# Reordered seams of a two-layer attention kernel: tail logits, mixing products, kernel 3, values

## The diff under test

- Opening: VectorE makes the ternary weights ahead of its last copy of embedded tokens; the constant ones are written in the opening.
- First stage, last four steps: of the two pairs of first logits of a step, one pair (and its maxima) now stands earlier than before, the other later, between the two halves of the landmark logits. The mixing products come one step later and in two halves between them.
- Middle, batch 0: all kernel 3 logits go to the eight banks first, then their exponentials, with the values behind each group; kernel 1's logits and exponentials follow in banks that have come free.
- Last stage: VectorE adds the residual ahead of splitting the maxima; TensorE makes the seventh logits ahead of the values of the third group.

```diff
@@ opening, VectorE
+                    dve.memset(ones[:], 1.0)
...
-                    for n in range(4, NTILE // 4, 2):
-                        embedded(n)
-
+                    embedded(4)
                     dve.wait_ge(hsum_ready, 1)
...
                     dve.tensor_tensor(wt[:], wt[:], neg, ALU.subtract)
+                    embedded(6)
@@ first stage, VectorE
-                    dve.memset(ones[:], 1.0).then_inc(start_done, 1)
...
+                        first_maxima(b, 0)
                         if has(b - 1):
...
-                        if TAIL <= b < NB:
-                            for n in range((b - TAIL) * 2, (b - TAIL) * 2 + 2):
...
+                        first_maxima(b, 1)
@@ first stage, TensorE
+                        if TAIL <= b < NB:
+                            first_logits((b - TAIL) * 2)
                         if has(b - 1):
...
+                        mixing(b, 0)
+                        logits(b + 1, 0)
                         if TAIL <= b < NB:
-                            for n in range((b - TAIL) * 2, (b - TAIL) * 2 + 2):
-                                first_logits(n)
-                        logits(b + 1, 0)
+                            first_logits((b - TAIL) * 2 + 1)
+                        mixing(b, 1)
                         logits(b + 1, 1)
-                        if b in (TAIL - 1, TAIL):
-                            mixing_weights(b - TAIL + 1)
-                        if b == TAIL + 1:
-                            mixed_weights()
@@ middle, ScalarE, first()
                         for g in range(G):
-                            exponentials3(0, g, J * (g % 2))
-                            exponentials1(0, 0, g, J * (g % 2))
-                        copy_y3T(0)
+                            act.wait_ge(t3_ps, g + 1)
+                            act.activation(four(p3, g), bank(2 * g, 2), ACT.Exp, scale=2.0).then_inc(e3_done, 1)
+                        for n, (g, base) in enumerate(FIRST1):
+                            act.wait_ge(st_ps, n + 1)
+                            act.activation(four(p1[0], g), bank(base, 2), ACT.Exp, scale=2.0).then_inc(e1_done, 1)
+                            if n == 0:
+                                copy_y3T(0)
@@ middle, TensorE, first()
                         for g in range(G):
-                            transposed_logits(0, g, False, J * (g % 2))
-                        kernel3_values(0)
+                            first_transposed3(g)
+                        pe.wait_ge(e3_done, 1)
+                        values_group(0, 0)
+                        for n in range(1, G):
+                            pe.wait_ge(e3_done, n + 1)
+                            first_transposed1(*FIRST1[n - 1])
+                            last = values_group(0, n)
+                        last.then_inc(y3T_ps, 1)
+                        pe.wait_ge(e1_done, 1)
+                        first_transposed1(*FIRST1[3])
                         values_to_landmarks(0)
@@ last stage, VectorE
-                        maxima_parts(b + 1, 0)
                         if has(b - 2):
                             dve.wait_ge(bias_done, b - 1)
                             dve.wait_ge(four_ps, b - 1)
                             dve.tensor_tensor(res[:], res[:], bank(0).rearrange("p (t d) -> p t d", t=NT),
                                               ALU.add).then_inc(res_done, 1)
+                        maxima_parts(b + 1, 0)
                         maxima(b + 1, 4)
@@ last stage, TensorE
                         transposed_logits(b, 6)
+                        logits(b + 1, 6)
                         weighted_values(b, 2)
-                        logits(b + 1, 6)
                         transposed_logits(b, 7)
```

More of the change, by code:

```diff
@@ L122, in build @@
         opening = ExitStack()
+        ones = sb("ones", [P, P], F32, opening)
         expo_outer = [sb(f"expo{x}", [P, H, M], F32, opening) for x in (0, 2)]
@@ L524, in build @@
             msum = sb("msum", [P, 1], F32, tmp)
-            ones = sb("ones", [P, P], F32, tmp)
             names = ("ln_stat", "ln_rstd_done", "y_done", "ln_step", "pow_step", "yT_ps", "yT_done", "q_ps", "k_ps",
@@ L670, in _ @@
                 def _(dve):
-                    dve.memset(ones[:], 1.0).then_inc(start_done, 1)
                     dve.memset(vall[:].rearrange("p b (n w) -> p (b n) w", w=VW)[:, :, HD:VW], 1.0).then_inc(start_done, 1)
-                    dve.wait_ge(start_done, 2)
+                    dve.wait_ge(start_done, 1)
                     def maxima(b, f):
@@ L680, in maxima, with first_maxima @@
                                               op=ALU.max, negate=True).then_inc(max_done, 1)
+                    def first_maxima(b, i):
+                        if TAIL <= b < NB:
+                            n = (b - TAIL) * 2 + i
+                            out = bank(1, 2)
+                            dve.wait_ge(first_ps, n + 1)
+                            dve.tensor_reduce(nmaxn[:, 0, 2 * n:2 * n + 2], out[:, :, 0:L], axis=AX.X, op=ALU.max, negate=True)
+                            dve.tensor_reduce(nmaxn[:, :, 2 * n:2 * n + 2].rearrange("p c j -> p j c")[:, :, 1:3],
+                                              out[:, :, L:2 * L].rearrange("p j (c n) -> p j c n", c=2),
+                                              axis=AX.X, op=ALU.max, negate=True).then_inc(first_done, 1)
                     for b in STEPS:
@@ L751, in _ @@
                 def _(pe):
-                    pe.wait_ge(start_done, 2)
+                    pe.wait_ge(start_done, 1)
                     def logits(c, f):
@@ L763, in logits, with mixing_weights @@
                             last.then_inc(s_ps, 1)
-                    def mixing_weights(a):
-                        if a == 0:
+                    def mixing_weights(a, o):
+                        if a == 0 and o == 0:
                             pe.wait_ge(in_fft, 32)
                             pe.wait_ge(yT_done, NB)
-                        else:
+                        elif o == 0:
                             pe.wait_ge(pr_ready, a)
[L772 to L791, removed]
+                        cols = slice(o * P, o * P + P)
@@ new lines, in mixing_weights @@
+                        for k in range(NK):
+                            pe.matmul(bank(0)[:, o * D:(o + 1) * D], wri[:, a, k, cols], cs[:, 0, k, :],
+                                      start=k == 0, stop=False)
+                            last = pe.matmul(bank(0)[:, o * D:(o + 1) * D], wri[:, 1 - a, k, cols],
+                                             cs[:, 1 + a, k, :], start=False, stop=k == NK - 1)
+                        if o == NK - 1:
+                            last.then_inc(pr_ps, 1)
@@ new lines, in mixed_weights @@
+                    def mixed_weights(o):
+                        if o == 0:
+                            pe.wait_ge(pr_ready, 2)
+                        cols = slice(o * P, o * P + P)
+                        for k in range(NK):
+                            pe.matmul(bank(0)[:, o * D:(o + 1) * D], prT[:, 0, k, cols], cs[:, 0, k, :],
+                                      start=k == 0, stop=False)
+                            last = pe.matmul(bank(0)[:, o * D:(o + 1) * D], prT[:, 1, k, cols], cs[:, 2, k, :],
+                                             start=False, stop=k == NK - 1)
+                        if o == NK - 1:
+                            last.then_inc(wf_ps, 1)
@@ L793, in first_logits, with mixing @@
+                    def mixing(b, o):
+                        if b in (TAIL, TAIL + 1):
+                            mixing_weights(b - TAIL, o)
+                        if b == TAIL + 2:
+                            mixed_weights(o)
                     def first_logits(n):
@@ L880, in build @@
                      "cu_dve", "thin_done", "x_ps", "xT_done", "xo_ps", "out_step",
-                     "h_done", "clear", "zT_ps", "zT_done", "z_ps", "ya_done", "repeated")
+                     "h_done", "clear", "zT_ps", "zT_done", "z_ps", "ya_done", "repeated",
+                     "t3_ps", "e3_done", "e1_done")
             (stk_loaded, k2_loaded, s_ps, nmax_done, st_ps, exp_done, y3T_ps, y3T_done, yn_ps, yn_step, yn_done, kk_ps, e0_done, sq_ps,
              sq_act, sq_dve, cu_ps, cu_act, cu_dve, thin_done, x_ps, xT_done, xo_ps,
-             out_step, h_done, clear, zT_ps, zT_done, z_ps, ya_done, repeated) = (sem("ny_" + n) for n in names)
+             out_step, h_done, clear, zT_ps, zT_done, z_ps, ya_done, repeated,
+             t3_ps, e3_done, e1_done) = (sem("ny_" + n) for n in names)
             LAST = ITERS - 1
@@ L901, in cube, with four @@
                 return (b * 2 + half_) * (LAST * NU) + k * NU
+            FIRST1 = ((0, 2), (1, 4), (3, 6), (2, 2))
+            def four(p, g):
+                return p[:, g * J:(g + 1) * J, :].rearrange("p (a j) l -> p a (j l)", a=2)
             def batches(eng, ahead_first, both, output):
```

(55 more changed lines are left out.)

## The program it belongs to

```python
def reference(x, ...):                       # x: 16 x 256 token ids, width 256, 16 heads
    h = tok(x)                               # embedding beside projected STFT magnitudes
    h = h + landmark_attention(layernorm(h)) # 128 landmarks
    h = h + layernorm(h) @ (ternary(weight) * scale).T
    h = h + causal_attention(layernorm(h))
    h = h + real(ifft(fft(layernorm(h)) @ w)) + bias
    return h

# landmark_attention
kernel_1 = softmax(Q @ K_lm.T); kernel_2 = softmax(Q_lm @ K_lm.T); kernel_3 = softmax(Q_lm @ K.T)
X = (kernel_1 @ iterative_inv(kernel_2)) @ (kernel_3 @ V)

# iterative_inv: V = K.T / max(sum of K's columns), then six times
KV = K @ V;  V = 0.25 * V @ (13*I - KV @ (15*I - KV @ (7*I - KV)))
```

## The kernel as it stood

| | |
|---|---|
| time, median of 3 runs | 1828.44 us (1821.32 to 1829.13) |
| profiled execution, its own time | 1827.4 us |
| its span in the trace | 1825.7 us |
| TensorE busy | 1616.6 us (89%) |
| VectorE busy | 1223.6 us (67%) |
| ScalarE busy | 1108.6 us (61%) |
| GpSimd busy | 623.8 us (34%) |
| mean granted TensorE clock | 0.952 |
| DMA | 180.81 MB, mean 99 GB/s |

### One profiled run, no edit

The page is one execution under the profiler, slowest core; times in us unless marked ns, Lnnn a source line. Parts: engine busy times, 40 slices in busy tenths (PEclk is TensorE's granted clock), DMA queues, the critical chain, the costliest instruction groups (busy, mean ns, idle before and its releaser), DMA issues. The chain is left out here.

```text
span 1825.7 us, 41223 instructions
## 1 busy us (share of the span) xinstructions
PE 1616.6 (89%) x15350; PEld 1431.7 (78%) x15350; DVE 1223.6 (67%) x3570; ACT 1108.6 (61%) x2760; POOL 623.8 (34%) x1192
## 2 busy tenths in 40 slices
PE   6766766999999999999999999999957899998875
PEld 5555655999999999998999999999945677776664
DVE  4468874776676677677667757766645677787753
ACT  2378864767766666675766667577633555555542
POOL 1458862222222222222222223232211343443332
PEclk9778986999999999999999999999978999999997
DMA  5479885033113303312320330330003444444430
GB/s 153 132 198 256 242 248 167 25 94 94 45 53 93 88 9 94 94 33 65 94 69 28 94 95 13 85 76 3 2 32 110 139 152 130 135 132 138 139 96 18
DMA packets 100544, 180.81 MB, mean 99 GB/s; under 512 B 16110, under 2 KB 78958, under 8 KB 92494
## 3 DMA queue, kind: packets, MB, share of 16 engines
q1 hardware_dynamic: 99910, 176.60, 34.7%
q10 hardware_dynamic: 432, 1.57, 0.2%
HBM read 110.88 MB, written 78.25 MB: 104 GB/s over the span
## 5 line engine op out<-in xcount | busy, mean ns | idle before, releaser
L965 POOL TENSOR_TENSOR ya<-ey,e 128x32 f32<-128x32 f32 x768 | 283.4, 380 | 752.7 <-ACT e L1002 747.7
L1222 PE MATMUL ps<-ey 128*128 128x144 f32 x3072 | 415.0, 288 | 3.0 <-DVE ey L1096 2.7
L1222 PEld LDWEIGHTS ps<-ey 128*128 128x128 f32 x3072 | 387.4, 190 | 13.7 <-DVE ey L1096 13.1
L1002 ACT ACTIVATE e<-ps 128x288 f32<-128x288 f32 x768 | 296.9, 419 | 143.1 <-PE ps L1222 110.0
L1246 PE MATMUL ps<-gu,e 128*128 128x144 f32 x2560 | 346.5, 289 | 0.4 <-DVE gu L1084 0.4
L1246 PEld LDWEIGHTS ps<-gu,e 128*128 128x128 f32 x2560 | 322.6, 190 | 10.0 <-issue 9.3
L1015 ACT ACTIVATE ey<-ps 128x288 f32<-128x288 f32 x640 | 248.7, 411 | 99.1 <-PE ps L1246 69.2
L1084 DVE SCALAR_TENSOR_TENSOR gu<-ey,e 128x256 f32<-128x256 f32 x640 | 270.6, 423 | 0.0
L1096 DVE SCALAR_TENSOR_TENSOR ey<-ey,ya 128x32 f32<-128x32 f32 x640 | 115.3, 189 | 189.7 <-ACT ey L1015 171.7
L1081 DVE SCALAR_TENSOR_TENSOR gu<-e,ey 128x32 f32<-128x32 f32 x768 | 158.7, 211 | 80.9 <-ACT e L1002 76.7
L1419 ACT ACTIVATE pT<-ps 128x768 f32<-128x768 f32 x128 | 103.7, 811 | 159.8 <-PE ps L1622 159.7
(11 more groups left out here) (195 smaller groups left out, 2954.1 us busy)
## 6 DMA issues: line engine op xcount, KB each, us to landing
k_scratch<-expo SPq DMA_DIRECT2D x16, 1024.0 KB, 4.7
k2n<-k_scratch SPq DMA_DIRECT2D x16, 1024.0 KB, 11.5
qstk<-tok_parts SPq DMA_DIRECT2D x16, 768.0 KB, 5.6
kstk<-tok_parts SPq DMA_DIRECT2D x16, 768.0 KB, 8.3
tok_parts<-partsb SPq DMA_DIRECT2D x32, 384.0 KB, 2.6
tok_parts<-partsb SPq DMA_DIRECT2D x32, 256.0 KB, 2.9
tok_parts<-tok_parts SPq DMA_DIRECT2D x28, 256.0 KB, 7.3
tok_parts<-partsa SPq DMA_DIRECT2D x18, 384.0 KB, 3.0
```

The costliest lines, as they stand in the source:

```text
L965: pool.tensor_tensor(ya[:, a], ey[:, a, :, P:EW], e2[:, a, :, P:EW], ALU.add).then_inc(ya_done, 1)
L1002: act.activation(e2[:, a], prod(a)[:, :, 0:EW], ACT.Copy).then_inc(sq_act, 1)
L1222: last = pe.matmul(prod(a)[:, i, 0:EW], ey[:, a, i, 0:P], ey[:, a, i, :], start=True, stop=True)
```

## A guess before measuring

The prediction saw TensorE hardly resting in the middle, some 1,000 us left alone, and gains only at its seams and in the last stage: 6 + 3 + 2.5 + 0.5 = 12 us, giving 1816 us, 1806 to 1825 in 8 cases of 10.

## Timing with the edit

The kernel needs nearly the same time, 0.43% less.

The changed kernel takes 1820.11 us (median of 20 runs, 1815.87 to 1828.42); the kernel before took 1827.99 us in the same comparison (20 runs, 1821.32 to 1838.76). The ratio is 0.9957, 95% interval 0.9945 to 0.9969: 7.9 us less, with an interval of 5.7 to 10.1 us. The profiled execution spans 1817.9 us against 1825.7 us.

A forecast was written before the change was run, and what follows sets the result against it.

The forecast's parts named there:

- First stage, 6 us forecast: First stage's tail: other products between the pairs gain half of TensorE's 11.6 us of waits for first pairs' maxima, 6 us.
- Turn to the middle, 3 us forecast: Middle's start: landmarks' values come about 6 us earlier, next batch's stacks are not issued earlier, so about 3 us stay.
- Last stage, 2.5 us forecast: Last stage: only batches that TensorE bounds gain 0.4 to 0.5 us; stores and loads set the others' step; 2.5 us.
- logits ahead of values hardly help: Last stage: this reorder gains little, since the eighth transposed logits and the exponentials behind them keep their place.
- Opening, 0.5 us forecast: Opening: moving the ternary weights gives nothing, as GpSimd's warm-up ends later, at 41.5; the moved memset gives 0.5 us.
- The risk named: Tail: mixing products delay landmark logits' second half 3.7 us in three steps; last stage loses a little; 1838 us.

## Afterwards

### Why the prediction was right or wrong

The main cause of the measured 7.9 us is the split of the two pairs of first logits in the last four steps of the first stage. Before, TensorE stood 11.6 us in four waits until VectorE had read the first pair's maxima; after, 1.6 us. With the pairs put back together and all else of the change kept, the kernel took 1831.67 us, and nothing was left of the gain (0.15% over before, interval 0.01% under to 0.32% over); with the tail's changes alone it took 0.49% less (interval 0.30 to 0.69%), as much as with everything.

**First stage, 6 us forecast, about 6 measured: right in size, not in its parts.** The stretch from the reciprocal of the row sums in step 11 to the end of the stage fell from 52.9 to 47.3 us. The forecast took half of the 11.6 us of waits for the first pair's maxima. In fact 10 us of them went and a good part came back as another wait, so that half came out right is in part luck. TensorE now reached the landmark logits of batch 15 before their stacks: SyncE issues two 1 MB stores of kernel 2 at 259.4 us and the eight stack loads behind them from 262.12 us on, and TensorE stood 5.64 us for the last one, until 272.08. Whether the stores hold the loads up was not tested. The mixing products' move has a share in this: with the products in their old place and the pairs split, this wait was 1.6 us and the stretch took 45.0 us, against 45.9 to 47.3 in the four kernels with both. The forecast named this move only as a risk; it cost 1 to 2 us in the traces.

The line of SyncE's queue and TensorE's first landmark logits behind it, in the changed kernel's timeline:

```profile
259.41 2.62 SPq L571 DMA_DIRECT2D k_scratch<-expo  x2
...
262.12 5.57 SPq L444 DMA_DIRECT2D lmstk<-lm_parts  x8
...
272.08 1.03 PE L764 MATMUL ps<-lmstk 96*128 96x128 bf16 x8 [5.64 <-DMA lmstk<-lm_parts]
```

**Turn to the middle, 3 us forecast, nothing measured: this step failed.** The forecast gave kernel 3's early values 6 us, and took back 3 us since the next batch's stacks would be released at the same time as before. The early values were worth 4.5 us: VectorE's idle time before the first reciprocal fell from 14.05 to 9.50 us. The wait for the stacks was 3.48 us, although the values came less early, because the release came later: SyncE waits for the fourth group of kernel 1's logits, which now wait for an exponential behind all of kernel 3's, so the first stack load was issued 9.3 us after the stage's first clear (301.36 less 292.06) and not 7.7 us as before (305.86 less 298.20). And the wait was followed by a lower clock, which the forecast had at nothing: sixteen matmuls behind it took 3.85 us, the next sixteen 2.12 us, with a granted clock of 0.62 and 0.68 in the stretches behind the wait, a mix of TensorE's two levels of 1.2 and 2.4 GHz; that is 1.7 us more. 4.5 less 3.5 less 1.7 is a loss of 0.7 us, and from the stage's first clear to batch 1's reciprocal the kernel took 77.4 us where it had taken 76.7. Two more kernels with the new order took 76.0 and 77.3 us there, so by then the new order had gained nothing; that it lost something is not shown. The Trainium skill describes such a fall of the clock in "TensorE: Matmul & The Clock Gate", section "HAM oscillation — how this bites in real kernels": a wait for a transfer between bursts of matmuls lets the array fall back to its lower clock, and the next burst starts at it. The trace agrees that the clock fell behind the wait, by those 3.85 us, but the fall came a little later than that: the logits right behind the wait still took 0.28 us each, as they did later at full clock. When two of the four stacks were loaded as soon as kernel 3's logits had read the old ones, the wait fell to 0.6 us, the clock stayed at 1.00, the stretch took 72.1 us, and the whole kernel was 0.77% faster than before (interval 0.56 to 0.99%). With the old order of kernel 3 put back the stretch took 76.5 us and the kernel was no slower than with the new order (0.48% under before, against 0.43%).

**Last stage, 2.5 us forecast, none measured: this step failed too.** The forecast took the step for bounded by TensorE in five or six of the 16 batches (2.5 us at 0.4 to 0.5 each), and let those keep what the moves save. The two moves together did more to TensorE's waits than the forecast's "logits ahead of values hardly help" allowed: between 1400 and 1730 us, 8.6 us for the maxima and 6.9 us ahead of the transposes became 3.8 us. But after the change another chain holds TensorE up in every step: store of the key parts, store of the shift rows, load of the shift rows. TensorE waited for that load 6 times, 6.6 us, before, and 13 times, once in each step, 17.1 us, after. The steps with the shortest such waits did fall, from 25.06 to 24.56 us between the output sums (`res`) of successive batches, which is the 0.5 us forecast, in four of the twelve full steps; the others took 24.9 to 26.9 us. With the two moves alone the kernel took 1829.72 us against 1830.42, a ratio of 1.0001 (0.9984 to 1.0018). That the two profiled executions differ by 2.2 us in this stage proves nothing: eight executions of this stage lay between 545.8 and 556.1 us, in no order of with and without.

**Opening, 0.5 us forecast, 0.2 measured.** The ternary weights end at 37.6 us and not at 40.9, and it doesn't matter, since GpSimd's warm-up ends at 41.5 us in both, as forecast. The first statistics of the next stage start at 42.83 us against 43.01.

**The risk named** (the mixing products hold back the landmark logits, and the last stage loses a little, 1838 us) did not come, but its first half is real, in size 1 to 2 us and not 11. The measured 1820.11 us lies inside 1806 to 1825, 4 us above the likeliest case of 1816, because 6 us of the forecast 12 were right and two terms, 3 and 2.5 us, came to nothing. A gain of over 0.5%, to which the forecast gave 0.65, is not what was measured: 0.43%, interval 0.31 to 0.55%.

What stays open: why step 12 gets longer when the mixing products stay where they were; and whether the last stage keeps a gain of up to 2.9 us, or loses about as much, is beyond the interval of these runs. The parts that the traces show (about 6 us from the first stage, nothing clear from the rest) fall some 2 us short of the 7.9 us, within the interval of 5.7 to 10.1.

### What to carry to other kernels

When a producer is made earlier, look up what releases the next batch's loads: if the release is the last reader of a shared buffer, an order that serves the first consumer can move that last reader, and so the loads, later. Split such a release by buffer. And count a wait as gained only when the next chain that ends at the same place has been put beside it: in the last stage 11.7 of 15.5 us of waits were taken away, 10.5 us came back as waits for another transfer, and the time stayed.

### What the runs showed of the hardware that had not been expected

The granted clock also fell behind short waits. In the last stage of the changed kernel TensorE waited 1.56 us for shift rows, up to 1699.96, after 6.35 us of work in the 8 us before, and ran the next 4 us at 0.66:

```profile
1692.00:1700.00 8.00, 6.35 (x75) 5.19 (x74) 6.59 (x14) 2.82 (x4) 2.76 (x5) 1.00 0.44 125
1700.00:1704.00 4.00, 4.00 (x36) 3.20 (x37) 0.86 (x3) 1.79 (x3) 2.01 (x3) 0.66 0.79 236
```

Of the steps compared, those with such a dip took 26.9 to 27.4 us between the output sums of successive batches (granted clock 0.94 over the step), and long ones without it 25.9 to 26.3 us (1.00). The length of the wait alone does not decide it: in the kernel with only the last stage's two moves, waits of 2.39 and 2.31 us for the same rows left the clock of the next 4 us at 1.00, and waits of 1.76 and 1.75 us were followed by 0.58 and 0.61. What decides was not found.
